# Untransposed attention outputs, and the attention mask written into the score accumulators by ScalarE and VectorE

## The diff under test

The output of `pv` is stored as it is (head and element on the partitions, with the sum of the exponentials as a 17th row), without the transposes and without the division. The sums are loaded once per batch element, inverted by VectorE and stored in a DRAM tensor of their own. The cross-attention stage loads outputs and inverted sums (each repeated for 16 rows), multiplies them on VectorE, and splits the product; it has no transposes of its own for them. The mask is no longer added by a product: ScalarE copies it into the bank of the next head's first half, VectorE into that of a head's second half, and the score products accumulate onto it. Some semaphores are merged.

```diff
 def attention_plan():
...
         at += [(t + n, "score_exp", r, n) for n in range(HR)]
+        at += [(t + n - 0.45, "seed", r, n) for n in range(HR) if r or n]
...
-            at += [(t + 4 * g + 5.6, "pv", r, g), (t + 4 * g + 7.75, "o_t", r, g)]
+            at += [(t + 4 * g + 5.6, "pv", r, g), (t + 4 * g + 7.0, "o_out", r, g)]
...
+        at += [(t + 5.5, "den_in", b), (t + 6.5, "den_inv", b), (t + 7.5, "den_out", b)]
...
+        def seed(eng, head, half):
+
+            e, width = 2 * head + half, COLS - T if half else T
+            eng.wait_ge(exp_done, e - 2)
+            out, src = ps_e[e % 3][:, 0:width], mask_s[:].rearrange("p a w q -> p (a w q)")[:, 0:width]
+            if half:
+                eng.tensor_copy(out, src).then_inc(seeded[1], 1)
+            else:
+                eng.activation(out, src, ACT.Copy).then_inc(seeded[0], 1)
...
-                if kind == "o_t" and step[2] == GROUPS - 1:
-                    sp.wait_ge(norm_done, GROUPS * (r + 1))
-                    sp.dma_start(o_dram[r // PER_BATCH, :, (r % PER_BATCH) * FR:(r % PER_BATCH + 1) * FR].rearrange("(i p) f -> p i f", p=P),
-                                 o_n[:, r % 2]).then_inc(o_stored[r % 2], 16)
+                if kind == "o_out":
+
+                    g = GROUPS * r + step[2]
+                    sp.wait_ge(o_copied, g + 1)
+                    h = (HR * r + 4 * step[2]) % HEADS
+                    sp.dma_start(o_dram[r // PER_BATCH, h:h + 4].rearrange("h d t -> (h d) t"), o_sb[:, g % 2]).then_inc(o_stored[g % 2], 16)
...
 @@ ScalarE, score_exp @@
                         act.activation(probs[:, head % SLOTS, c0:c1], ps_e[e % 3][:, 0:c1 - c0], ACT.Exp).then_inc(exp_done, 1)
+                        if half == 0 and 1 <= head < B * HEADS - 1:
+                            seed(act, head + 1, 0)
...
 @@ VectorE @@
+                if kind == "seed":
+                    seed(dve, HR * r + step[2], 1)
...
-                if kind == "o_t":
...
-                    dve.reciprocal(r_den[:, g % 2], heads[:, :, :, DK]).then_inc(den_done, 1)
...
-                    for i in range(TILES):
-                        last = dve.tensor_tensor(
-                            o_n[:, r % 2, i, step[2] * 64:(step[2] + 1) * 64].rearrange("p (h d) -> p h d", h=4),
-                            heads[:, i, :, 0:DK], r_den[:, g % 2, i].unsqueeze(2).broadcast_to([P, 4, DK]), ALU.mult)
...
 @@ TensorE, score_exp @@
                         if e >= 3:
-                            pe.wait_ge(exp_done, e - 2)
+                            pe.wait_ge(seeded[half], (e - 2 + half) // 2)
                         for j in (2 * half, 2 * half + 1):
                             c0, width = 2 * P * (j % 2), min(2 * P, T - j * P)
                             mm = pe.matmul(ps_e[e % 3][:, c0:c0 + width], k_st[0:MROWS, r % STACKS, h, j * P:(j + 1) * P],
-                                           q_st[0:MROWS, r % STACKS, h, j * P:j * P + width], start=j % 2 == 0, stop=False,
+                                           q_st[0:MROWS, r % STACKS, h, j * P:j * P + width], start=False, stop=j % 2 == 1,
                                            skip_group_check=True)
-                        c1 = c0 + width
-                        right = mask_e[:].rearrange("p w q -> p (w q)")
-                        if c1 == T:
-                            right = right.unsqueeze(1).broadcast_to([P, 2, 2 * P])
-                            mm = pe.matmul(ps_e[e % 3][:].rearrange("p (a w) -> p a w", a=2), id_b[:], right, start=False, stop=True, skip_group_check=True)
-                        else:
-                            for a0, width in ((0, 2 * P), (2 * P, P)):
-                                mm = pe.matmul(ps_e[e % 3][:, a0:a0 + width], id_b[:], right[:, 0:width], start=False,
-                                               stop=True, skip_group_check=True)
                         mm.then_inc(e_full, 1)
...
-                if kind == "o_t":
-                    g = GROUPS * r + step[2]
-                    ps, full = take_bank(step)
-                    pe.wait_ge(o_copied, g + 1)
-                    for i in range(TILES):
-                        mm = pe.transpose(ps[:, i * P:(i + 1) * P], o_sb[:, i * P:(i + 1) * P], c.id_f[:])
-                    mm.then_inc(full, 1)
...
@@ cross @@
-            sp.dma_start(on_sb[:, 0], o_dram[0].rearrange("(i p) f -> p i f", p=P)).then_inc(on_in[0], 16)
+            def load_o(b):
+
+                per = HEADS // KC
+                for k in range(KC):
+                    heads = o_dram[b, k * per:(k + 1) * per]
+                    sp.dma_start(on_sb[:, b % 2, k], heads[:, 0:DK]).then_inc(on_in[b % 2], 16)
+                    sp.dma_start(den_sb[:, b % 2, k], rden_dram[b, k * per:(k + 1) * per].unsqueeze(1).broadcast_to([per, DK, T])
+                                 ).then_inc(on_in[b % 2], 16)
...
+            def divide(b):
+
+                dve.wait_ge(on_in[b % 2], 16 * 2 * KC * (b // 2 + 1))
+                dve.tensor_tensor(on_sb[:, b % 2], on_sb[:, b % 2], den_sb[:, b % 2], ALU.mult).then_inc(div_done, 1)
...
+                if step == ("o_t", 0, 0):
+                    divide(0)
+                if kind == "a_t" and b and step[2] == 0:
+                    divide(b)
+                if step == ("kx", 0):
+                    dve.wait_ge(den_moved, 16)
+                    dve.reciprocal(den[:], den[:]).then_inc(den_inv, 1)
```

More of the change, by code:

```diff
@@ L37 @@
 ROWS_S = D // PIECES
+CONSTS = 16
 NEG = -1e30
@@ L96, in attention_plan @@
         for g in range(GROUPS):
-            at += [(t + 4 * g + 5.6, "pv", r, g), (t + 4 * g + 7.75, "o_t", r, g)]
+            at += [(t + 4 * g + 5.6, "pv", r, g), (t + 4 * g + 7.0, "o_out", r, g)]
     at += [((7.0 if n < 8 else 15.0) + 3 * n, "fill", n) for n in range(PIECES * KC)]
     at += [(8 * PER_BATCH * b - 33.0, "load_x", b) for b in range(1, B)]
+    for b in range(B - 1):
+        t = HR * PER_BATCH * (b + 1)
+        at += [(t + 5.5, "den_in", b), (t + 6.5, "den_inv", b), (t + 7.5, "den_out", b)]
     at += [(29.1, "entry_in", 0), (31.1, "entry_w", 0)]
@@ L119, in later, with attention @@
     return [step for *_, step in sorted(out)]
-def attention(nc, c, x_t, wq_t, wk_t, wv_t, parts_dram, o_dram, idx_row, idx_col, atoms, eaw, imp_t, w_t, s_dram):
+def attention(nc, c, x_t, wq_t, wk_t, wv_t, parts_dram, o_dram, rden_dram, idx_row, idx_col, atoms, eaw, imp_t, w_t, s_dram):
     plan, times = attention_plan()
-    general = [s for s in plan if s[0] in ("proj_q", "proj_k", "proj_v", "max_t", "o_t", "entry_w", "entry_v", "entry_s")]
+    general = [s for s in plan if s[0] in ("proj_q", "proj_k", "proj_v", "max_t", "entry_w", "entry_v", "entry_s")]
     bank_of = {s: (n % 2, n // 2) for n, s in enumerate(general)}
     s_order = {s: n for n, s in enumerate(s for s in plan if s[0] == "score_max")}
-    vector_plan = later(plan, times, ("proj_q", "proj_k", "o_t", "entry_v", "entry_s", "split_x"), ("proj_v", "max_t", "entry_w"), 0.4)
+    vector_plan = later(plan, times, ("proj_q", "proj_k", "entry_v", "entry_s", "split_x"), ("proj_v", "max_t", "entry_w"), 0.4)
     p_order = {s: n for n, s in enumerate(s for s in plan if s[0] in ("proj_q", "proj_k"))}
@@ L154, in attention @@
         rest = sb("rest", [P, T], F32)
-        o_sb = sb("o_sb", [P, T], F32)
-        o_n = sb("o_n", [P, 2, TILES, FR], F32)
-        r_den = sb("r_den", [P, 2, TILES, 4], F32)
+        o_sb = sb("o_sb", [P, 2, T], F32)
+        den = sb("den", [P, P], F32)
         n_max = sb("n_max", [P, 2, HR, TILES], F32)
@@ L164, in attention @@
         mask_e = sb("mask_e", [P, 2, P], BF16)
+        mask_s = sb("mask_s", [P, 2, 2, P], BF16)
         id_b = sb("id_b", [P, P], BF16)
@@ L203, in attention @@
         m_step, e_full, exp_done = sem("m_step"), sem("e_full"), sem("exp_done")
-        pv_done, o_copied, den_done, norm_done = (
-            sem("pv_done"), sem("o_copied"), sem("den_done"), sem("norm_done"))
+        seeded = [sem(f"seeded{i}") for i in range(2)]
+        pv_done, o_copied = sem("pv_done"), sem("o_copied")
+        den_moved, den_inv = sem("den_moved"), sem("den_inv")
         o_stored = [sem(f"o_stored{i}") for i in range(2)]
@@ L273, in _ @@
                     sp.wait_ge(x_lo_done, r)
-                    sp.wait_ge(x_lo_pool, 1)
+                    sp.wait_ge(const_done, CONSTS + 1)
                     for i in range(2):
@@ L296, in _ @@
                     load_entries(r + 1)
-                if kind == "o_t" and step[2] == GROUPS - 1:
-                    sp.wait_ge(norm_done, GROUPS * (r + 1))
-                    sp.dma_start(o_dram[r // PER_BATCH, :, (r % PER_BATCH) * FR:(r % PER_BATCH + 1) * FR].rearrange("(i p) f -> p i f", p=P),
-                                 o_n[:, r % 2]).then_inc(o_stored[r % 2], 16)
+                if kind == "o_out":
[3 more added lines that the diff above has]
```

(96 more changed lines are left out.)

49 lines of the change are left out of this document (19 added, 30 removed).

## What the kernel has to compute

```python
nb = T // bs                      # bs = window = 128, so 4 blocks of queries
scores = jnp.einsum('bhnrd,bhncd->bhnrc', qb, kw) * scale   # kw: the block of keys before, and its own
dist = bs + r - c
key_global = i * bs - bs + c
valid = (dist >= 0) & (dist <= window) & (key_global >= 0)
scores = jnp.where(valid[None, None], scores, jnp.finfo(scores.dtype).min)
probs = jax.nn.softmax(scores, axis=-1)
out = jnp.einsum('bhnrc,bhncd->bhnrd', probs, vw)
out = out.reshape(B, H, T, dk).transpose(0, 2, 1, 3).reshape(B, T, D)
return out @ Wo.T
...
x = _layernorm(x + attention, axis=-1)
```

## The kernel as it stood

| what | value |
|---|---|
| time, median of 3 runs | 948.78 us (946.24 to 951.04) |
| the profiled execution's own time | 949.55 us |
| its span in the profile | 946.7 us |
| TensorE busy | 713.8 us (75%) |
| VectorE busy | 556.8 us (59%) |
| ScalarE busy | 334.9 us (35%) |
| GpSimd busy | 185.9 us (20%) |
| TensorE between 200 and 300 us | 90.75 us busy, granted clock 0.95 |

### Profiler output for the unedited kernel

How to read it: one execution, slowest core, us unless ns; L and a number is a source line. 1 busy time by engine, 2 the same in 40 slices (tenths; PEclk the granted TensorE clock), 3 DMA queues, 4 the chain that set the end, 5 groups by cost and what they waited for, 6 DMA issues and landing times. The chain is left out here.

```text
span 946.7 us, 14608 instructions
## 1 busy us (share of the span) xinstructions
PE 713.8 (75%) x4933; PEld 545.6 (58%) x4933; DVE 556.8 (59%) x1971; ACT 334.9 (35%) x589; POOL 185.9 (20%) x184
## 2 busy tenths in 40 slices
PE   4569898898989989998948788888731299999300
PEld 3437576575767657675526666666621278888300
DVE  5366666666766776667317676777649922222265
ACT  4105344343444434435623323222145433333113
POOL 2000110001012233332011010101012332231384
PEclk9789899998999999899969999999955599999755
DMA  6657566764568665544061131111035355555476
GB/s 221 134 117 157 145 146 173 172 138 139 138 164 181 131 126 108 112 83 59 25 227 63 67 93 63 45 45 44 21 136 161 105 159 167 164 166 146 123 243 210
DMA packets 68986, 121.14 MB, mean 128 GB/s; under 512 B 14067, under 2 KB 37363, under 8 KB 65843
## 3 DMA queue, kind: packets, MB, share of 16 engines
q1 hardware_dynamic: 56323, 101.08, 39.5%
q0 software_dynamic: 10288, 18.75, 8.5%
q10 hardware_dynamic: 2304, 0.40, 0.3%
HBM read 75.66 MB, written 44.04 MB: 126 GB/s over the span
## 5 line engine op out<-in xcount | busy, mean ns | idle before, releaser
L468 DVE CUSTOM_DVE_ANT_0 masked<-ps_s,mask 128x256 bf16<-128x256 f32 (+1 forms) x512 | 172.0, 386 | 131.8 <-PE ps_s L590 125.6
L404 ACT ACTIVATE probs<-ps_e 128x512 f32<-128x512 f32 (+1 forms) x256 | 125.3, 543 | 102.2 <-PE ps_e L616 87.9
L590 PE MATMUL ps_s<-k_st,q_st 96*128 96x256 bf16 (+1 forms) x512 | 88.3, 271 | 36.1 <-DVE n_max L468 26.3
L609 PE MATMUL ps_e<-q_st,k_st 99*128 99x256 bf16 (+1 forms) x512 | 93.9, 265 | 1.4 <-DMA q_st<-m_part 1.0
L1276 DVE TENSOR_TENSOR l_lo<-ps_x,l_hi 128x512 fp32r<-128x512 f32 x39 | 27.0, 691 | 98.4 <-ACT l_hi L1177 98.4
L345 POOL DMA_INDIRECT s_dram<-e_value,e_index x32 | 50.8, 1588 | 119.0 <-DMA s_dram<-e_value,e_index 106.5
L590 PEld LDWEIGHTS ps_s<-k_st,q_st 96*128 96x128 bf16 x512 | 35.9, 100 | 60.8 <-DVE n_max L468 37.9
L609 PEld LDWEIGHTS ps_e<-q_st,k_st 99*128 99x128 bf16 x512 | 48.7, 100 | 28.5 <-issue 5.7
L652 PE MATMUL ps_o<-probs,v_sb 128*17 128x256 f32 (+1 forms) x1024 | 59.9, 378 | 0.3 <-ACT probs L404 0.3
L1142 POOL DMA_INDIRECT xg<-x_dram,pair_token x39 | 38.8, 995 | 90.2 <-PE ps_x L1328 76.0
L577 PE MATMUL ps_g<-x_hi,w_hi 128*128 128x512 f32 x128 | 41.7, 452 | 15.9 <-ACT x_hi L370 11.5
(11 more groups left out here) (224 smaller groups left out, 1486.9 us busy)
## 6 DMA issues: line engine op xcount, KB each, us to landing
parts_dram<-parts SPq DMA_DIRECT2D x32, 384.0 KB, 2.6
y_dram<-s_raw SPq DMA_DIRECT2D x39, 256.0 KB, 2.0
s_dram<-x_raw SPq DMA_DIRECT2D x16, 512.0 KB, 4.8
s_raw<-s_dram SPq DMA_DIRECT2D x16, 512.0 KB, 4.1
k_st<-parts_dram SPq DMA_DIRECT2D x16, 384.0 KB, 5.8
q_st<-parts_dram SPq DMA_DIRECT2D x16, 384.0 KB, 7.4
x_raw<-in_x_t SPq DMA_DIRECT2D x4, 1024.0 KB, 12.0
k_st<-parts_dram SPq DMA_DIRECT2D x16, 256.0 KB, 7.8
```

Source lines behind the costliest of these rows:

```text
L404: act.activation(probs[:, head % SLOTS, c0:c1], ps_e[e % 3][:, 0:c1 - c0], ACT.Exp).then_inc(exp_done, 1)
L468: last = dve.tensor_tensor_reduce(out=masked[:, s % 2, n * width:(n + 1) * width], in0=ps_s[s % 2][:, n * width:(n + 1) * width], in1=mask ...
L590: mm = pe.matmul(ps[:, n * width:(n + 1) * width], q_st[0:ROWS, r % STACKS, h, i * P:(i + 1) * P], k_st[0:ROWS, r % STACKS, h, (i + 1) * P ...
L609: mm = pe.matmul(ps_e[e % 3][:, c0:c0 + width], k_st[0:MROWS, r % STACKS, h, j * P:(j + 1) * P], q_st[0:MROWS, r % STACKS, h, j * P:j * P ...
```

## Expected

TensorE was taken to bound the attention stage (busy 90.75 us of 100). From 948.8 us, minus 38 in attention, plus 2 in its last heads, plus 4 in cross-attention, gave about 917 us, range 896 to 946.

## Timing with the edit

The kernel now needs 11.4% more time.

The changed kernel takes 1058.74 us (median of 4, 1053.41 to 1073.0) as against 948.34 us (946.24 to 951.04) before: 1.114 times as long, 95% interval 1.107 to 1.121. The forecast was 917 us. The variants' profiled executions lay within 0.3% of their medians.

The account below looks back on a forecast made before the run.

Parts of the forecast that it names:

- 0.39 us of mask products a head: Attention: time the mask products of a head's two halves hold TensorE, 50 us in all, counted as TensorE's saving.
- 13 us of transposes: Attention: four transposes a group occupy TensorE about 0.4 us, 13 us over 32 groups; part of the 63 us upper bound.
- VectorE is 83% busy, so part of the gain turns into waits; I count 60%: Attention: VectorE at 2.4 us a head in a 2.9 us loop; 38 us of TensorE's 63 us counted as gain.
- The prices: Attention, per head: ScalarE's 512-wide mask write at 0.54 us, VectorE's 384-wide one at about 0.4 us.
- ScalarE is not a bound: Attention: one added mask write a head takes ScalarE from 42% to about 65% busy in a shorter loop.
- The loss in these heads: Last heads of attention, where VectorE has little to do: perhaps 2 us given back to ScalarE's added writes.
- The outputs: Up to 13 us of transposes saved in attention; cross-attention loses 0 to 8 us, say 4, to divisions and later loads.
- The other side: Attention: late VectorE mask writes stall TensorE 0.5 us a head beyond the saving; about 965 us, slower given 0.10.

## Review

### Why the prediction was wrong

The forecast was 917 us (896 to 946), 3% faster; the kernel takes 1058.7 us, 11% slower.

**The main cause.** VectorE's copies of the mask into the accumulators cost 58 us of the 110: with the second half's mask put back on TensorE and all else as changed, the kernel took 1000.7 instead of 1058.7 us. The untransposed outputs cost 35.5 us (mask by products everywhere, outputs untransposed: 987.7 us beside 952.2 before), ScalarE's copies the other 13 us. The three make 107 of the 110 us; the rest is the difference between the two medians of the kernel before (948.3 and 952.2).

**TensorE was to lose 0.39 us of mask products a head, 50 us in all, and 13 us of transposes: with the copies in the chain, the mask products were worth almost nothing as time.** When the same products were run again on top of the copies, with zeros in place of the mask, the kernel went from 1058.7 to 1066.3 us only. TensorE stood still in front of VectorE's copies for 84.6 us in the changed kernel and for 67.4 us with the zero products, which fit into that. What the products cost in the kernel before is another question, and open: no run drops them without putting a copy in their place.

**"VectorE is 83% busy, so part of the gain turns into waits; I count 60%": the step that failed.** It took the cost of VectorE's added copy from busy shares, as a discount of 40% (25 us) on TensorE's gain, when the copies in place of the second halves' products made the kernel 58 us longer. VectorE never came near its limit (65.6 us busy of 100 between 300 and 400 us). What counts is the chain: the exponential of a head frees the accumulator, the copy must fill it (0.55 us), and only then may TensorE go on; VectorE takes its work in order, with row maxima ahead of the copy, and TensorE, in order too, does not hand out the next row maxima until it is past that head. So each engine's delay is passed to the other. Two changes show that both the place and the duration count: with the copy moved 0.45 of a head earlier in VectorE's order the kernel took 1026.4 us; with the copy at its place but 16 columns wide, which leaves out most of the second half's mask, 1030.3 us. By the first the wait moved rather than vanished (TensorE's for the copy 84.6 to 14.1 us, VectorE's for the exponential 19.1 to 59.7 us).

That VectorE can't bring the copy forward by itself is what the Trainium skill says in "Perfetto Trace Analysis", section "Tensor Engine Instruction (MATMUL, LD_WEIGHTS)": ScalarE, VectorE and GpSimd are "strict FIFO". The trace agrees: in one head of the changed kernel the bank is free at 309.97 us, but the copy starts at 312.53, directly behind a row maximum, while TensorE stands still for it from 311.85 on (1.29 us, to 313.14).

**The prices.** VectorE's copy was put at about 0.4 us and took 554 ns for 384 columns; ScalarE's at 0.54 us and took 598 ns for 512. The 0.54 us were the mean of exponentials over 512 and over 384 columns; one over 512 takes 0.60 us by itself, as long as the copy. Both prices were too low, and not by enough to decide the sign: 0.15 and 0.06 us at 127 heads are 20 and 7 us if none of it is hidden.

**"ScalarE is not a bound": half right.** Its share of busy time stayed at 48% where 65% had been forecast, yet its copies cost 13 us. They too lie between one exponential and the next scores, and in ScalarE's order between the two exponentials of a head. With only ScalarE copying, TensorE waited 21.8 us for it. The last heads, where there is little other work to fill in, show it best. Timeline lines from the end of attention, with only ScalarE copying: the product with the values, one for four heads, and between two of them the score products of three heads:

```profile
486.26 3.19 PE L670 MATMUL ps_o<-probs,v_sb 128*17 128x256 f32 x32
...
491.15 0.39 PE L636 MATMUL ps_e<-q_st,k_st 99*128 99x256 bf16 x2 [0.86 <-ACT ps_e L238]
...
492.79 0.39 PE L636 MATMUL ps_e<-q_st,k_st 99*128 99x256 bf16 x2 [0.86 <-ACT ps_e L238]
...
494.42 0.61 PE L636 MATMUL ps_e<-q_st,k_st 99*128 99x256 bf16 x2 [0.54 <-ACT ps_e L238]
...
495.71 3.19 PE L670 MATMUL ps_o<-probs,v_sb 128*17 128x256 f32 x32
```

and the product with the values in the kernel before:

```profile
463.29 1.71 PE L652 MATMUL ps_o<-probs,v_sb 128*17 128x256 f32 x32
...
468.86 1.71 PE L652 MATMUL ps_o<-probs,v_sb 128*17 128x256 f32 x32
```

Four heads take 9.45 us instead of 5.57. About 1.5 us of the 3.9 are the product itself, 3.19 us instead of 1.71, at a granted clock of 0.54 (486 to 490 us), mostly its lower level, as against 1.00. The other 2.4 us are the chain: a head takes 1.6 to 1.8 us whether its score products last 0.39 or 0.61 us, with a wait for ScalarE's copy of 0.86 or 0.54 us in it. The loss in these heads had been put at 2 us in all; here it is 3.9 us for four heads.

**The clock: no term of the forecast, in part a consequence, and its share open.** The granted clock fell from 0.95 to 0.82 between 200 and 300 us and to 0.57 in the last heads. It isn't what started the loss. With the products by zero on top it was 0.86 and 0.84, and attention still ended at 571 us against 574; with both copies on ScalarE the kernel took 1010.2 us, 49 us less, at a clock of 0.77 between 200 and 300 us. But it adds to the loss: one group of twelve projection products held the array for 4.43 us at a granted clock of 0.62, as against 2.84 us at 1.00 before. No run has the copies at the old clock of 0.95, so how much of the 58 us the clock adds isn't shown. The Trainium skill says in "TensorE: Matmul & The Clock Gate", section "What's actually happening", that "the default state is throttled, and activity releases the throttle"; the trace agrees as far as the clock is lower in the stretch where TensorE waits more (0.82 at 77.39 us busy of 100, 0.95 at 90.75). A forecast that takes work away from the busiest engine must still ask whether the rest runs at the old clock.

**The outputs: wrong sign in attention, too small behind it.** The forecast had up to 13 us of transposes saved in attention and a loss of 4 us (0 to 8) in the cross-attention stage; with untransposed outputs and no copies the stages measured 12 and 23 us longer. In attention VectorE stops three times for a transfer of the sums that lands 9 us after its issue (17.8 us of waits), a step of the diff that the forecast didn't count at all; that this is where the 12 us go is argued from the waits. In the cross-attention stage VectorE waits 15.5 us for its first data, with work behind it that needs none of them, and ScalarE then another 10.2 us for a piece of the context whose load SyncE issues late, behind a store that waits for VectorE. The first exponential comes 15 us later than before.

**The other side was named and mispriced.** The forecast gave "seeds reached late, TensorE stalls at every head" as the way to a slower kernel, at 965 us and with a chance of 0.10. It is what happened, 94 us above that figure. The figure doesn't follow from its own terms: 0.5 us more than the gain at each of 128 heads is 64 us, and with the 10 us at the cross-attention stage the kernel would take about 1023 us. What this sum still lacks are the row maxima that wait in turn, and the clock.

### What to carry to other kernels

Before work is moved from the busiest engine to an idler one, draw the chain that the accumulator goes through (freed, seeded, multiplied, read) and ask what stands ahead of the new link in the other engine's in-order queue; a share of busy time says nothing about it. A product by TensorE next to its own scores needs no semaphore beyond the one that frees the bank, and here the products of the heads' second halves were 58 us cheaper than 127 copies, each with a wait at either end. A small step that waits for a DMA doesn't belong in the order of an engine that others wait for: the ways out would be to put the transfer far ahead of it, or the step on an engine that has nothing due; neither was tried here.

### What the runs showed that I had not expected

- With copies in the chain, TensorE's removed work cost 7.6 us when put back, of the 50 us for which it holds the array by the estimate of 0.39 us a head.
- The copy of 384 columns from a bf16 tile into an accumulator took VectorE 554 ns; of 512 columns, ScalarE 598 ns, as long as an exponential over 512 columns (0.60 us).
- In the last heads, with ScalarE's copies alone, a head took 1.6 to 1.8 us at either level of the clock: the copy and its waits set the pace there, not TensorE.
- A transfer of 64 KB of sums from DRAM, one element row per head, landed 8.5 to 9.4 us after its issue inside attention, as against 2.6 us for a store of 384 KB.
- The placing of one step by 0.45 of a head in a static order was worth 32 us of 1059.
